# Gating moved from ScalarE and VectorE into one VectorE operation in a chunked retention kernel

## The diff under test

`ot_sc` and ScalarE's four scalings per group go. VectorE makes `og_sb` from `o_win`, the reciprocal root and `ggb` in one `scalar_tensor_tensor`. ScalarE copies `o_ps` to `o_win` first and squares it after; the semaphore `sOT` now counts the squares, and the copy waits until the group before has used its place in `o_win`.

```diff
                     WG(te, sAT.h, b["at"] + c + 1)
                     WG(te, sOE.h, b["oe"] + c - 1)
+                    WG(te, sOT.h, b["ot"] + c - 1)
                     WG(te, sS.h, b["st"] + 2 * c)
...
                     if c % 4 == 3:
-                        WG(v, sOE.h, b["oe"] + 4 * w + 4)
-                        WG(v, sOT.h, b["ot"] + 4 * w)
+                        WG(v, sOT.h, b["ot"] + 4 * w + 4)
...
                         _quake_rsqrt(v, G.rr_sb[:, 0:4], G.qk3[:, 0:4],
                                      G.qk1, G.qk2, sem=sRr)
+                        v.drain()
+                        WG(v, sOE.h, b["oe"] + 4 * w + 4)
                         for cc in range(4):
                             cw = 4 * w + cc
-                            WG(v, sOT.h, b["ot"] + 4 * w + cc + 1)
                             WG(v, sTog.h, b["tog"] + cw - 3)
-                            ins = v.tensor_mul(
+                            ins = v.scalar_tensor_tensor(
                                 out=og_sb[:, (cw % 4) * 512:(cw % 4 + 1) * 512],
-                                in0=ot_sc[:, (cc % 2) * 512:(cc % 2 + 1) * 512],
-                                in1=ggb[:, cw * 512:(cw + 1) * 512])
+                                in0=o_win[:, cc * 512:(cc + 1) * 512],
+                                scalar=G.rr_sb[:, cc:cc + 1],
+                                in1=ggb[:, cw * 512:(cw + 1) * 512],
+                                op0=ALU.mult, op1=ALU.mult)
                             sOGv.inc(ins)
...
                     WG(sc, sTo.h, b["to"] + c + 1)
+                    WG(sc, sOGv.h, b["ogv"] + c - 3)
+                    sc.copy(out=o_win[:, (c % 4) * 512:(c % 4 + 1) * 512],
+                            in_=o_ps[:, par * 512:(par + 1) * 512]).then_inc(sOE.h, 1)
+                    sOE.n += 1
                     WG(sc, sRr.h, b["rr"] + w - 1)
-                    WG(sc, sOT.h, b["ot"] + c - 3)
                     sc.activation(out=sq_scr[:, :],
                                   in_=o_ps[:, par * 512:(par + 1) * 512],
                                   func=AF.Square,
                                   accum_out=G.ss_sb[:, (w % 2) * 4 + (c % 4):
-                                                    (w % 2) * 4 + (c % 4) + 1])
-                    sc.drain()
-                    sc.copy(out=o_win[:, (c % 4) * 512:(c % 4 + 1) * 512],
-                            in_=o_ps[:, par * 512:(par + 1) * 512]).then_inc(sOE.h, 1)
-                    sOE.n += 1
-                    if c % 4 == 3:
-                        sc.drain()
-                        WG(sc, sRr.h, b["rr"] + w + 1)
-                        for cc in range(4):
-                            cw = 4 * w + cc
-                            WG(sc, sOGv.h, b["ogv"] + cw - 1)
-                            sc.activation(out=ot_sc[:, (cc % 2) * 512:(cc % 2 + 1) * 512],
-                                          in_=o_win[:, cc * 512:(cc + 1) * 512],
-                                          func=AF.Identity,
-                                          scale=G.rr_sb[:, cc:cc + 1]).then_inc(sOT.h, 1)
-                            sOT.n += 1
+                                                    (w % 2) * 4 + (c % 4) + 1]
+                                  ).then_inc(sOT.h, 1)
+                    sOT.n += 1
```

More of the change, by code:

```diff
@@ L352, in _phase_attn @@
     o_win = SB("o_win", [128, 4 * 512], BF16)
-    ot_sc = SB("ot_sc", [128, 2 * 512], BF16)
     og_sb = SB("og_sb", [128, 4 * 512], BF16)
```

## What the kernel has to compute

```python
o = chunk_retention(q, k, v, gamma)          # S_new = gC * S + k^T v, per chunk
var = jnp.mean(o * o, axis=-1, keepdims=True)
o = o * jax.lax.rsqrt(var + EPS) * gn_weight
o = o * silu(x @ Wg)                         # then o @ Wo
```

## Where the time went without the edit

| what | value |
|---|---|
| time, median of 2 runs | 3156.95 us (3111.72 and 3202.17) |
| profiled execution, its own time | 3119.15 us |
| its span, slowest core | 3117.4 us |
| spans of the 8 cores | 3090.8 to 3117.4 us |
| TensorE matmul busy | 2333.3 us (75%) |
| ScalarE busy | 903.6 us (29%) |
| VectorE busy | 773.7 us (25%) |
| TensorE idle before the key transposes (L541), until ScalarE's `ktok` | 311.2 us, 120 times |
| TensorE idle before the output transposes (L523), until ScalarE's `og_st` | 98.1 us, 48 times |
| granted TensorE clock, mean of the slowest core | 0.859 |
| granted clock, 420 to 432 us (first head's loop) | 0.50 |

### Profiler output for the unedited kernel

One profiled execution on the slowest core, in us unless ns is written; L12 is line 12 of the kernel. 1 busy time (PEld: TensorE's weight loads), 2 busy tenths in 40 slices (PEclk: granted clock), 3 DMA queues, 4 the chain that ended last, 5 costly groups with the idle time before them and its releaser, 6 DMA issues. The chain is left out here.

```text
span 3117.4 us, 32473 instructions; the slowest of 8 cores (3090.8 to 3117.4 us)
## 1 busy us (share of the span) xinstructions
PE 2333.3 (75%) x10608; PEld 1039.4 (33%) x10608; DVE 773.7 (25%) x1745; ACT 903.6 (29%) x1688; POOL 295.2 (9%) x436
## 2 busy tenths in 40 slices
PE   1394967759529999999924949677594399999999
PEld 0141423324214434444412414233242144444444
DVE  2323334233300011211223233342424001112112
ACT  3534344343411111111035343443434111111110
POOL 2010010100030121022020100101000301210210
PEclk9696977869569999999966969788796699999999
DMA  8111020100077576477371100201000865765753
GB/s 171 54 16 29 11 38 18 28 28 1 16 133 152 90 69 64 134 73 75 98 152 54 26 20 11 38 18 29 26 1 18 155 139 89 74 81 121 75 54 115
DMA packets 295314, 202.05 MB, mean 65 GB/s; under 512 B 210544, under 2 KB 259824, under 8 KB 295024
## 3 DMA queue, kind: packets, MB, share of 16 engines
q0 software_dynamic: 234240, 96.50, 26.6%
q1 hardware_dynamic: 60912, 103.48, 10.6%
HBM read 254.45 MB, written 41.94 MB: 95 GB/s over the span
## 5 line engine op out<-in xcount | busy, mean ns | idle before, releaser
L850 PE MATMUL P<-xnT,wgu 128*128 128x512 bf16 x1536 | 352.0, 383 | 33.2 <-DMA wgu<-fuw 24.7
L906 DVE TENSOR_TENSOR hT<-sg_sc,P 128x1024 bf16<-128x1024 bf16 x96 | 117.3, 1221 | 931.3 <-PE P L861 931.3
L861 PE MATMUL P<-xnT,wgu 128*128 128x512 bf16 x1536 | 347.2, 379 | 0.0
L877 PE MATMUL P<-wd_sb,hT 128*128 128x512 bf16 x1536 | 332.2, 379 | 6.7 <-DVE hT L906 6.7
L781 PE MATMUL P<-wo_sb,ogl 128*128 128x512 bf16 x1024 | 234.1, 393 | 98.1 <-DMA wo_sb<-wo 72.4
L541 PE MATMUL kt_ps<-id_sb,kT 128*128 128x128 bf16 x256 | 43.2, 264 | 311.3 <-ACT ktok L645 311.2
L889 ACT ACTIVATE sg_sc<-P 128x1024 bf16<-128x1024 f32 x96 | 98.3, 1024 | 569.7 <-PE P L850 569.7
L599 DVE SCALAR_TENSOR_TENSOR S<-S,U_ps 128x512 bf16<-128x512 bf16 x240 | 154.2, 684 | 290.5 <-PE U_ps L570 290.5
L850 PEld LDWEIGHTS P<-xnT,wgu 128*128 128x128 bf16 x1536 | 147.4, 98 | 229.1 <-issue 67.3
L436 PE MATMUL U_ps<-wg_sb,xnT 128*128 128x512 bf16 x1024 | 222.3, 379 | 0.0
L436 PE MATMUL U_ps<-wv_sb,xnT 128*128 128x512 bf16 x1024 | 222.3, 379 | 0.0
(11 more groups left out here) (86 smaller groups left out, 2301.9 us busy)
## 6 DMA issues: line engine op xcount, KB each, us to landing
wgu<-fgw POOLq DMA_DIRECT2D x96, 256.0 KB, 4.7
wgu<-fuw POOLq DMA_DIRECT2D x96, 256.0 KB, 5.5
ln_x<-x SPq DMA_DIRECT2D x32, 512.0 KB, 6.0
og_spill<-og_st SPq DMA_DIRECT2D x128, 128.0 KB, 1.7
ogl<-og_spill SPq DMA_DIRECT2D x128, 128.0 KB, 2.6
xc_sb<-x SPq DMA_DIRECT2D x32, 512.0 KB, 4.4
out<-o_sb SPq DMA_DIRECT2D x32, 512.0 KB, 5.8
wd_sb<-fdw POOLq DMA_DIRECT2D x48, 256.0 KB, 39.5
```

The source lines that it names most:

```text
L850: ins = te.matmul(fgps[:, n * 512:(n + 1) * 512], wgu[:, par * 1024 + k * 128: par * 1024 + (k + 1) * 128], G.xnT[:, k * T + tok0 + n * 51 ...
L861: ins = te.matmul(fups[:, n * 512:(n + 1) * 512], wgu[:, 2048 + par * 1024 + k * 128: 2048 + par * 1024 + (k + 1) * 128], G.xnT[:, k * T + ...
L877: ins = te.matmul(ps[:, n * 512:(n + 1) * 512], hT[:, k * 1024 + mc * 128:k * 1024 + (mc + 1) * 128], wd_sb[:, k * D + n * 512:k * D + (n ...
L906: ins = v.tensor_mul(out=hT[:, m * 1024:(m + 1) * 1024], in0=sg_sc[:, (m % 2) * 1024:(m % 2 + 1) * 1024], in1=fups[:, :])
```

## Expected

A three-engine chain, broken by ScalarE at every fourth chunk, sets the pace; VectorE's serial part then remains. About 75 us plus 34 us off the profiled 3119 gives 3010, with the clock 3005 us, between 2955 and 3070.

## Timing with the edit

New time over old: 0.9554, so faster.

The changed kernel takes 2975.8 us (median of nine runs, 2971.76 to 2985.29) where the kernel before takes 3115 us (four runs, 3107.87 to 3118.99): a ratio of 0.9554, 95% interval 0.9538 to 0.957, so about 139 us or 4.5% less.

What follows compares the result with a forecast made beforehand.

Steps and rivals of the forecast that it cites:

- the clock: TensorE: shorter pauses may let its clock rise a little sooner, taking the forecast from 3010 to 3005 us.
- The main cause: Every fourth chunk: ScalarE's wait for roots (97.3 us) and four scalings (85.7 us) delay the next keys; the change removes both.
- The term for the fourth chunks: Step across a fourth chunk: state update starts near 429.1 instead of 432.27, 3.1 us saved 24 times, about 75 us.
- The term for the ends of the loops: Last four chunks' transposes start one fused operation after the roots, 1.46 us apart: 4.2 us in each of 8 loops, 34 us.
- The fear: VectorE's fused operation takes 1.8 us, state update 1.6 us later 24 times, about 3150 us; chance of slower 0.03.

## Looking back

### Why the prediction was right, and what its sum left out

The prediction, 3005 us with a range of 2955 to 3070, held: the kernel takes 2976, 139 us less than before, where a gain of 109 was worked out (and 5 more allowed for the clock). The kernel works in chunks of 128 tokens, 16 to a loop; it has eight loops, and after every fourth chunk VectorE makes the reciprocal roots.

**The main cause is the one forecast: ScalarE no longer stands in series between the reciprocal roots and the next chunk's keys.** Before, at every fourth chunk, ScalarE waited 2.9 to 3.4 us for VectorE's roots, scaled four outputs for about 2.75 us and only then scaled the keys that TensorE needed. With everything of the change in place, but ScalarE made to wait for the roots and then to do four scalings that nobody reads, the kernel took 0.9927 of the time before: 116 of the 139 us were gone. The kernel before with nothing but ScalarE's new order in a chunk (copy first, square after, no drain between them) took 0.9946, and the intervals of the two overlap: the fused operation itself, with ScalarE held as before, is worth nothing clear.

**The two in a row cost far more than each by itself.** The changed kernel with the wait alone put back loses 39 us, with four scalings alone 17, with both 116. VectorE needs 2.95 us from the roots to the next state update anyway; what ScalarE and TensorE do in that time is hidden. Either part alone mostly fits beside it. Both in a row do not: with both, the state update waits 2.56 us for TensorE, with the wait alone 0.22 (each at the first fourth chunk of a loop). The idle time listed for ScalarE (97 us of waiting for the roots) was therefore no price for the wait: in the kernel that kept only the wait ScalarE waited 103 us for the roots (75.3 in front of the copies of the transposes, 27.7 in front of the keys), and it lost 39.

**The term for the fourth chunks was right.** The prediction let VectorE set the new step, the time from one state update to the next across a fourth chunk, and put it at 6.9 us; the same place in the changed kernel shows 6.91, with no idle time in front of the update. It priced a fused operation at 0.64 us from the state update's; the record is 746 ns on average, and four of them take 2.74 us, so they follow each other by 0.66 (2.74 less 0.746, over three). The term of 75 us became 81, because the step at the second and third fourth chunk of a loop had been longer than the 10.07 us that the prediction took for all (10.57 and 10.66 us on average, the first 9.83) and all now take about 7.

**The term for the ends of the loops was a little high:** 34 us forecast, 29.8 measured. The first transposes start 1.3 us after the roots (461.36 - 460.07), and not one fused operation of 0.64 later; the spacing of 1.46 us held. That the two terms together come to 111 us, so near the 109, is in part luck: one is 6 too low, the other 4 too high.

**The step that failed is the one left out: that all other chunks would run as before.** Two terms are missing from the sum. The step after each fourth chunk fell from 4.2 to 3.4 us, 20.5 us in all, since ScalarE and TensorE had already prepared that chunk while VectorE was busy: the key transposes that TensorE, in program order, does ahead of that chunk's output start 0.14 us before the state update (407.95 and 408.09 in the trace after), where they started 1.53 us behind it (the update at 432.27, and this line of the trace before):

```profile
433.80 0.37 PE L541 MATMUL kt_ps<-id_sb,kT 128*128 128x128 bf16 x2 [1.00 <-ACT ktok L645]
```

The new order has no part in that: with the fused operation and the old order this step is as short (9.98 us per loop for the three, 10.09 in the changed kernel, 12.65 before). And the diff's new order was not priced at all: with the copy in front of the square and no drain between them, ScalarE's turn is 1.52 instead of 1.78 us. The order alone made the kernel before 17 us faster; with the fused operation in place and the old order the kernel lost 23, and the remaining steps of a loop took 42.56 us instead of 39.97 (before 41.39, so 11.4 us less over eight loops). Why these steps with the old order are longer than before, no run shows. The 20.5 and the 11.4 are the 32 us that the sum lacked.

**The clock gave nothing that shows.** The prediction allowed 5 us for a TensorE clock that rises sooner. The granted clock averaged 0.64 over eight windows on the loops before and 0.66 after (0.644 and 0.648 as means of all eight cores), and TensorE's busy time in them did not fall. The sums over these windows (span, then the busy time of each engine), before:

```profile
sum 780.00, PE 364.22 PEld 158.43 DVE 299.92 ACT 369.87 POOL 48.12; mean PE 45.53 PEld 19.80 DVE 37.49 ACT 46.23 POOL 6.01
```

and after:

```profile
sum 640.00, PE 367.30 PEld 155.60 DVE 330.93 ACT 270.91 POOL 48.59; mean PE 45.91 PEld 19.45 DVE 41.37 ACT 33.86 POOL 6.07
```

TensorE is busy for 364 and 367 us; all of the 140 us is waiting that went away. ScalarE has 99 us less to do, VectorE 31 more. Between kernels with the old and the new order the clock did differ: the changed kernel with the old order has 0.631 in the loops and TensorE busy for 376 us, against 0.648 and 368 (means of eight cores), so some 8 of the 23 us may be the clock's.

**The fear did not come true.** The strongest way to a slower kernel was a fused operation of 1.8 us on VectorE (its own terms put the state update 1.5 us later then, and not 1.6). They follow each other by 0.66, and the move alone, as eight plain operations on VectorE, keeps 125 of the 139 us. So it is the move from ScalarE to VectorE that pays; the fusion adds about 14 us, which is not clear of the noise (the intervals of the two ratios, 0.9599 and 0.9554, overlap).

### What to carry to other kernels

Price a pause in a loop over several engines as the longest chain through it, and ask of each part what would still be waiting if it were gone: here a wait of some 3.4 us and 2.6 us of work cost 39 and 17 us one at a time and 116 us together. Work that needs a late result should go to the engine that makes that result, if that engine has the time, so that engines with nothing to do with it need not stop in program order. And read the whole diff for small changes in every turn: an order that made ScalarE's turn 0.26 us shorter was worth 17 to 23 us over 128 chunks, some of it perhaps by the clock.

### What was not expected of the hardware

On VectorE, one fused operation on 512 bf16 elements is no faster than two plain ones that do the same. Groups by line, VectorE, of a kernel that does the scaling and the product as eight plain operations for every four chunks (busy us, mean ns, idle before):

```profile
L630 DVE TENSOR_TENSOR og_sb<-ot_sc,ggb 128x512 bf16<-128x512 bf16 x128 | 45.8, 420 | 4.5
L622 DVE TENSOR_SCALAR ot_sc<-o_win,rr_sb 128x512 bf16<-128x512 bf16 x128 | 36.5, 348 | 6.8 <-issue 6.8
```

and with the fused one:

```profile
L623 DVE SCALAR_TENSOR_TENSOR og_sb<-o_win,rr_sb,ggb 128x512 bf16<-128x512 bf16 x128 | 87.6, 746 | 9.6 <-issue 9.6
```

348 and 420 ns against 746, and 82.3 against 87.6 us in all; from one start to the next it is 0.26 and 0.34 us against 0.66. The Trainium skill ("Vector Engine (DVE) Microarchitecture Reference", section 5.1, Performance modes) lists copy, cast, tensor_scalar and tensor_tensor among the operations that run two 16-bit elements per cycle, and does not name this one. The trace agrees: `tensor_tensor` starts every 0.34 us, this one every 0.66.

Four scalings of this size take 2.56 to 2.75 us on ScalarE (710 to 714 ns each) and 1.14 us on VectorE (348 ns each). The Trainium skill ("ScalarE: Activation LUTs", What ACT_TABLE_LOAD costs) gives an activation 186 ns and 0.833 ns per element, with about 93 ns for each operand read per partition; an estimate from that page for 512 elements is 706 ns, and the traces agree.
